# y kept in memory by feature over a sequence: short pieces out, rows with the token ahead back, and four steps in another order

## The chip, the cores and the metric

The kernel runs on the 8 cores of one Trainium2 chip. Each core has five engines that run their own instruction lists side by side and wait for each other through semaphores: TensorE (PE in the profile, matrix products), VectorE (DVE), ScalarE (ACT), GpSimd (POOL) and SyncE (SP), which here issues nearly all transfers between the core's memory and the chip's. The metric is the device time in microseconds (us) of the slowest core.

## The reference

One layer over 16 sequences of 1024 tokens with 512 features, in float32. Two of the sequences fall to each core, and no core needs another's data.

```
qkv  = x @ Wqkv.T + bqkv;  q, k = rope(rmsnorm(q)), rope(rmsnorm(k))       (16 heads of 32)
attn = linear attention: relu(q) . (sum over the sequence of relu(k) x [v, 1]), divided by its last column
h    = x + rmsnorm(attn @ Wout.T + bout);   y = layernorm(h)
xr, xk = mu * y + (1 - mu) * y_prev          (y_prev: y of the token before, zero at a sequence's start)
out  = layernorm(y + sigmoid(xr @ Wr) * (relu(xk @ Wk)**2 @ Wv))
```

The sum over the sequence means that attention of a sequence can only start when all its keys and values are there. The second half needs y by feature (features on the partitions), and with it y of the token before.

## The kernel before

A core's 2048 tokens are 16 tiles of 128 (8 a sequence) or 8 blocks of 256 (b = 0 to 7, two tiles each). Every product in float32 is made of three, from a high and a low part of each operand (`_hi`, `_lo`): ScalarE rounds the high part, VectorE or GpSimd subtracts it for the low part. Work is laid out in slots s = 0 to 32, in one program per engine, written out by hand, each engine going strictly in its program's order:

- Slots 0 to 15 make q, k and v of tile s. At s = 9 the first sequence's sums are folded with Wout (`fold_`), and from then on the slot also does attention and the output product (into `psum_o`) of tile n = s - 9: `q_transposes`, `q_high`, `q_low`, `o_bias`, `o_product`. Slot 16 folds the second sequence.
- One slot later come the rmsnorm, the residual and the layernorm of tile m = s - 10 (`o_norm`, `residual`, `h_stats`, `y_write`).
- From slot 12 on y of tile s - 12 is turned by feature. VectorE transposes 32 x 32 squares (`y_transpose`, one buffer `y_blocks`); SyncE sends the squares to a tensor `y_mid` in the chip's memory (`y_leave`, four transfers a tile) and, once they have landed, fetches them into `yT` with features on partitions (`y_return`, four transfers a tile). GpSimd copies the last column of the block before into column 0 (`token_before`, counted by `p_c`).
- Slots 16 to 32 mix and run the second half, a block over two slots. In the first slot of block b: `key_product`, receptance of one tile; in the second: value of one tile, receptance and value of the other. For block b + 1 ScalarE makes the parts with y_prev (`before_part`, eight a block, the first four for the key), VectorE adds y (`mixed`), ScalarE rounds (`mixed_high`), VectorE or GpSimd make the low part (`mixed_low`). While attention still runs (up to slot 24) the key's mix of block b + 1 stands in the second slot of b, afterwards in the first (`key_mix_ahead`).

Two orders matter below. In slot 17 ScalarE runs `q_high`, four `before_part` of block 1, then `o_bias`, and TensorE's `o_product` waits for that bias. In slot 16 SyncE issues the leave of tile 4 and then the return of block 1:

```python
                if within(s - Y_LAG, TILES) is not None:
                    y_leave(s - Y_LAG)
                if s == MIX_START:
                    for t in range(BT):
                        y_return(BT + t)
```

Names in the profile: many buffers are cut out of one tensor `area`, `wa_hi` and `wa_lo` also hold the later weights and the mixed inputs, `area_r` the squared key activation. `y_mid<-y_blocks` is the leave, `area<-y_mid` the return.

Of the kernel before, what the change touches and what calls it, by code (L numbers as in the profile page):

```python
# [28 lines left out]
F32 = mybir.dt.float32  # L29
F32R = mybir.dt.float32r  # L30

P = 128
# [6 lines left out]
Y_LAG = ATTN_LAG + 3  # L39
# [12 lines left out]
def postnorm_layer(nc, x, x_T, w_kqv, b_kqv, g_kq, w_out, b_out, g_out, w_ffn, mu_rk,  # L52
# [23 lines left out]
    Y_BACK = 16 * BT * GROUPS  # L76
# [3 lines left out]
    y_mid = nc.dram_tensor("y_mid", (TILES, GROUPS, GROUPS, SQ_SIDE, KC * SQ_SIDE), F32, kind="Internal").ap()  # L80
# [29 lines left out]
    with ctx:  # L110
# [68 lines left out]
        y_blocks = sb("y_blocks", [P, GROUPS, KC * SQ_SIDE])  # L179
# [111 lines left out]
        def _(sp):  # L291
# [19 lines left out]
            def y_leave(t):  # L311

                sp.wait_ge(d_yb, t + 1)
                for j in range(GROUPS):
                    sp.dma_start(y_mid[t, :, j], y_blocks[:, j]).then_inc(y_out, 16)
# [5 lines left out]
            def y_return(t):  # L321

                b, i = divmod(t, BT)
                sp.wait_ge(y_out, 16 * GROUPS * (t + 1))
                if b == 0:
                    sp.wait_ge(d_x, TILES)
                elif b == 1:
                    sp.wait_ge(p_kr, TILES)
                need(sp, d_m, 2 * KC * (b - 1))
                need(sp, p_c, b)  # L330
                for g in range(GROUPS):
                    first = 1 + i * P + g * SQ_SIDE
                    sp.dma_start(yT[:, b % 2, :, first:first + SQ_SIDE],  # L333
                                 y_mid[t, g].rearrange("j f (c t) -> (j f) c t", t=SQ_SIDE)).then_inc(y_back[b % 2], 16)
# [21 lines left out]
            for s in range(SLOTS):  # L356
# [18 lines left out]
                if s == MIX_START - 1:  # L375
                    for t in range(BT):
                        y_return(t)
# [6 lines left out]
                if s == MIX_START:  # L384
                    for t in range(BT):
                        y_return(BT + t)
                if s == MIX_START + 1:
                    y_return(2 * BT)
                t = within(s - MIX_START - 1, TILES)
                if s > MIX_START and within(s - Y_LAG, TILES) is not None:  # L390

                    y_return(s - Y_LAG)
# [239 lines left out]
        def _(act):  # L632
# [125 lines left out]
            def before_part(b, i):  # L758

                c = i % KC  # L760
                if i == 0:
                    act.wait_ge(y_back[b % 2], Y_BACK * (b // 2 + 1))
                    act.wait_ge(p_c, b + 1)
                    act.wait_ge(p_mu, 1)
                need(act, a_m, 2 * PAIRS * (b - 1) + i // 2 + 1)
                if i < KC:
                    need(act, d_ml, PAIRS * (b - 1) + c // 2 + 1)
                else:
                    need(act, p_ml, PAIRS * (b - 1) + c // 2 + 1)
                nc.scalar.activation((mix_k, mix_r)[i // KC][:, c], yT[:, b % 2, c, 0:BLK], ACT.Copy,  # L770
                                     scale=mu_rest[:, 1 - i // KC, c:c + 1]).then_inc(a_p, 1)
# [63 lines left out]
            for s in range(1, MIX_START):  # L835
# [26 lines left out]
                if s == TB + 1:  # L862
                    take_transposes(0)
                    take_sums(0)
                    q_squares(s)
                    for c in range(KC):
                        fold_high(0, c)
                if s > 1:
                    k_bias(s + 1)
# [4 lines left out]
                if n is not None:  # L874
                    q_high(n)
# [8 lines left out]
            for s in range(MIX_START, SLOTS - 1):  # L884
# [23 lines left out]
                elif not second:  # L908
# [7 lines left out]
                    z_write(BT * b - 2)  # L916
                    key_act(b, 1)
                    if n is not None:
                        o_squares(n)
# [3 lines left out]
                    if attn_tile(s + 1) is None:  # L923
                        if m is not None:
                            y_write(m)
                        z_write(BT * b - 1)
                    gate_of(BT * b)
                else:
# [12 lines left out]
                    if b + 1 < BLOCKS:  # L941
                        mixed_high(b + 1, 0)
                        for i in range(KC, KC + 2):
                            before_part(b + 1, i)
                        mixed_high(b + 1, 1)
# [21 lines left out]
        def _(dve):  # L967
# [107 lines left out]
            def y_transpose(t):  # L1075
# [4 lines left out]
                    y_blocks[:, :, :].rearrange("p j (c t) -> p c j t", t=SQ_SIDE),  # L1080
# [91 lines left out]
            for s in range(1, MIX_START):  # L1172
# [25 lines left out]
                if m is not None:  # L1198
                    q_scale(n + 1)
                    h_stats(m)  # L1200
                q_gain(s)
                if n is not None:
                    q_low(n)
# [6 lines left out]
            for s in range(MIX_START, SLOTS):  # L1210
                n, m = attn_tile(s), tail_tile(s)
                b, second = mix_slot(s)
                if s == MIX_START:
# [11 lines left out]
                    y_transpose(s - Y_LAG)  # L1225
# [3 lines left out]
                    for i in range(PAIRS):  # L1229
                        key_low(0, i)  # L1230
                        for c in (2 * i, 2 * i + 1):
                            mix_w_low(val_hi, val_lo, val_stage, a_val, d_val, c)
                elif b == BLOCKS:
# [51 lines left out]
        def _(pool):  # L1285
# [72 lines left out]
            def token_before(b):  # L1358
# [4 lines left out]
                if b > 0:  # L1363
                    pool.wait_ge(y_back[(b - 1) % 2], Y_BACK * ((b + 1) // 2))
                if b % SEQ_BLOCKS == 0:
                    nc.gpsimd.memset(yT[:, b % 2, :, 0:1], 0.0).then_inc(p_c, 1)
                else:
                    nc.gpsimd.tensor_copy(yT[:, b % 2, :, 0:1], yT[:, 1 - b % 2, :, BLK:BLK + 1]).then_inc(p_c, 1)
# [44 lines left out]
            for s in range(MIX_START, SLOTS):  # L1413
                m = tail_tile(s)
                b, second = mix_slot(s)
                if s == MIX_START:
                    token_before(0)
# [14 lines left out]
                elif not second:  # L1432
# [5 lines left out]
                    if b + 1 < BLOCKS:  # L1438
                        token_before(b + 1)
# [7 lines left out]
                else:  # L1447
                    if b == 0:
                        o_rms(m)
                    if b == 0:  # L1450
                        token_before(1)
# [66 lines left out]
```

## Time and profile before

| | |
|---|---|
| median of 3 runs | 356.71 us (356.61 to 356.78) |
| the profiled execution | 356.95 us, span 355.2 us on the slowest core (352.4 to 355.2 over the cores) |
| busy share of the span | PE 96%, DVE 77%, ACT 64%, POOL 49% |
| transfers | 54947 packets, 30.84 MB, mean 87 GB/s; 35585 packets under 512 B |
| leave and return of y | 64 issues each, 64 KB each |
| chain that ended last | PE 40%, DVE 26%, issue 14%, POOL 5%, SP's queue 5%, DMA 5%, ACT 3% |

The span is what the profile covers; about 1.75 us of the execution lie around it. Matmuls overlap each other, so that a busy share of PE near 100% means that none waits, and a break costs a little more than the idle time shown. In a row of the timeline the last bracket gives the idle time of the engine before that instruction and what ended it.

### The profile page before, as it was taken

The page shows a single profiled execution, that of the slowest core. Times are in us where ns is not written, and L with a number is a line of the kernel's source. Part 1 is how long each engine was busy: PE and PEld are TensorE (multiplying, and loading weights), DVE is VectorE, ACT ScalarE, POOL GpSimd, SP SyncE. Part 2 cuts the span into 40 slices and gives each one's busy share as a digit, 9 for nine tenths or more (in the row PEclk, how much of TensorE's full clock was granted, in tenths as well). Part 3 has the DMA queues.
Part 4 walks back from the last instruction along what each step waited for, and adds up shares of the span by engine and source line. Part 5 has one row for each costly group of instructions (what it writes and reads, how often), then busy time and mean ns, then how long its engine had stood idle before and what let it go on. Part 6 is the DMA issues. An engine that isn't in the chain of part 4 may idle for free.

```text
span 355.2 us, 6463 instructions; the slowest of 8 cores (352.4 to 355.2 us)
## 1 busy us (share of the span) xinstructions
PE 341.9 (96%) x2167; PEld 283.1 (80%) x2167; DVE 271.8 (77%) x472; ACT 227.0 (64%) x463; POOL 174.2 (49%) x279
## 2 busy tenths in 40 slices
PE   8999999999999999999999999999999999989992
PEld 6787888888678888888777798898988989878872
DVE  3668765555889788886889999999999576584735
ACT  4766656567665566655779667577677775565641
POOL 2026754544316676557655358284583675132411
PEclk9999999999999999999999999999999999999998
DMA  7996000111102222136514143441434323332011
GB/s 167 326 309 206 31 32 30 31 30 61 59 1 61 59 62 57 33 80 116 173 53 77 43 76 89 115 109 37 111 93 108 87 72 88 90 85 68 31 47 72
DMA packets 54947, 30.84 MB, mean 87 GB/s; under 512 B 35585, under 2 KB 44417, under 8 KB 54914
## 3 DMA queue, kind: packets, MB, share of 16 engines
q1 hardware_dynamic: 54770, 30.29, 31.8%
q8 instruction: 17, 0.28, 0.3%
q14 instruction: 16, 0.13, 0.1%
q10 hardware_dynamic: 144, 0.13, 0.1%
HBM read 22.03 MB, written 8.39 MB: 86 GB/s over the span
## 4 chain that ended last, share of the span: by engine, by line
PE 40%; DVE 26%; issue 14%; POOL 5%; SPq 5%; DMA 5%; ACT 3%; DVEq 0%; POOLq 0%; ACTq 0%
DVE area L1099 4%; DMA y_mid<-y_blocks 4%; PE psum_v L414 4%; DVE stats L1067 4%; PE psum_v L416 3%; PE psum_v L417 3%; PE psum_q L414 3%; PE psum_q L416 3%; PE psum_k L414 3%; PE psum_k L416 3%; PE psum_q L417 3%; PE psum_k L417 3%; SPq L333 3%; DVE q_prod L1031 2%; DVE area_r L1111 2%
## 5 line engine op out<-in xcount | busy, mean ns | idle before, releaser
L1290 POOL TENSOR_TENSOR area<-area 128x256 f32<-128x256 f32 x32 | 24.1, 774 | 48.4 <-DVE area L1001 48.4
L1347 POOL TENSOR_SCALAR var_eps<-mean_var 128x1 f32<-128x1 f32 x31 | 10.9, 351 | 65.5 <-DVE mean_var L1069 64.8
L414 PE MATMUL psum_q<-wa_hi,key_hi 128*128 128x256 f32 x128 | 36.9, 288 | 2.1 <-DVE wa_lo L1106 2.1
L414 PE MATMUL psum_v<-wa_hi,area_r 128*128 128x512 f32 (+1 forms) x92 | 36.7, 398 | 0.0
L417 PE MATMUL psum_q<-wa_hi,key_lo 128*128 128x256 f32 x128 | 36.2, 283 | 0.0
L416 PE MATMUL psum_q<-wa_lo,key_hi 128*128 128x256 f32 x128 | 36.2, 283 | 0.0
L416 PE MATMUL psum_v<-wa_lo,area_r 128*128 128x512 f32 (+1 forms) x92 | 35.5, 386 | 0.0
L417 PE MATMUL psum_v<-wa_hi,area_r 128*128 128x512 f32 (+1 forms) x92 | 35.5, 386 | 0.0
L1384 POOL TENSOR_TENSOR wa_lo<-area,wa_hi 128x512 fp32r<-128x512 f32 x16 | 23.1, 1465 | 20.1 <-ACT wa_hi L782 20.1
L770 ACT ACTIVATE area<-area,mu_rest 128x256 f32<-128x256 f32 x56 | 24.5, 500 | 10.6 <-DMA area<-y_mid 10.6
L1290 POOL TENSOR_TENSOR q_ring<-area 128x256 f32<-128x256 f32 x32 | 24.1, 774 | 14.5 <-DVE area L1001 14.5
L1099 DVE SCALAR_TENSOR_TENSOR area<-area,mu 128x256 f32<-128x256 f32 x64 | 26.2, 472 | 3.1 <-ACT area L770 3.1
L1342 POOL TENSOR_TENSOR h_sum<-h_sum,x_res 128x512 f32<-128x512 f32 x16 | 23.0, 1437 | 10.9 <-DVE h_sum L1062 10.9
L782 ACT ACTIVATE wa_hi<-area 128x512 fp32r<-128x512 f32 x32 | 19.6, 624 | 12.4 <-DVE area L1099 12.4
L414 PEld LDWEIGHTS psum_q<-wa_hi,key_hi 128*128 128x128 f32 x128 | 24.5, 191 | 3.4 <-issue 2.3
L414 PE MATMUL psum_o<-fold_hi,qT_hi 128*128 128x512 f32 x64 | 25.7, 401 | 0.7 <-DVE qT_lo L1056 0.7
L414 PE MATMUL psum_k<-wa_hi,area_r 128*128 128x512 f32 x64 | 25.2, 394 | 0.6 <-DVE wa_lo L971 0.6
L414 PE MATMUL psum_q<-wa_hi,area_r 128*128 128x512 f32 x64 | 25.3, 395 | 0.0
L416 PE MATMUL psum_o<-fold_lo,qT_hi 128*128 128x512 f32 x64 | 25.0, 390 | 0.0
L416 PE MATMUL psum_k<-wa_lo,wa_hi 128*128 128x512 f32 x64 | 25.0, 390 | 0.0
L417 PE MATMUL psum_o<-fold_hi,qT_lo 128*128 128x512 f32 x64 | 24.9, 390 | 0.0
L414 PE MATMUL psum_k<-wa_hi 128*128 128x512 f32 x64 | 24.9, 390 | 0.0
(188 smaller groups left out, 1038.1 us busy)
## 6 DMA issues: line engine op xcount, KB each, us to landing
area<-x_T SPq DMA_DIRECT2D x16, 256.0 KB, 2.7
x_res<-x SPq DMA_DIRECT2D x16, 256.0 KB, 3.5
y_mid<-y_blocks SPq DMA_DIRECT2D x64, 64.0 KB
area<-y_mid SPq DMA_DIRECT2D x64, 64.0 KB, 2.8
out<-area SPq DMA_DIRECT2D x15, 256.0 KB, 2.8
y<-w_kqv SPq DMA_DIRECT2D x8, 256.0 KB, 6.9
y<-w_ffn SPq DMA_DIRECT2D x6, 256.0 KB, 8.1
q_ring<-w_kqv SPq DMA_DIRECT2D x4, 256.0 KB, 8.2
```

What stands on the lines that cost most here:

```text
L333: sp.dma_start(yT[:, b % 2, :, first:first + SQ_SIDE], y_mid[t, g].rearrange("j f (c t) -> (j f) c t", t=SQ_SIDE)).then_inc(y_back[b % 2], 16)
L414: nc.tensor.matmul(psum, lhs_hi(c), rhs_hi(c), start=(c == 0 and not onto), stop=False, skip_group_check=onto)
L416: nc.tensor.matmul(psum, lhs_hi(c), rhs_lo(c), start=False, stop=False, skip_group_check=onto)
L417: last = nc.tensor.matmul(psum, lhs_lo(c), rhs_hi(c), start=False, stop=(c == KC - 1), skip_group_check=onto)
L770: nc.scalar.activation((mix_k, mix_r)[i // KC][:, c], yT[:, b % 2, c, 0:BLK], ACT.Copy, scale=mu_rest[:, 1 - i // KC, c:c + 1]).then_inc(a ...
L782: nc.scalar.activation(hi[:, c:c + 2], mix[:, c:c + 2], ACT.Copy).then_inc(a_m, 1)
L1067: nc.vector.bn_stats(stats[:, place, 0, :], src).then_inc(stats_done, 1)
L1099: nc.vector.scalar_tensor_tensor(out=mix, in0=y_part, scalar=mu[:, 1 - i // KC, c:c + 1], in1=rest, op0=ALU.mult, op1=ALU.add).then_inc(d_ ...
L1290: last = nc.gpsimd.tensor_tensor(parts[0][:, :, side], parts[1][:, :, side], parts[2][:, :, 1 - side], ALU.add)
L1342: nc.gpsimd.tensor_tensor(h_sum[:, n % 2, :], h_sum[:, n % 2, :], x_res[:, n % 2, :], ALU.add) \
L1347: nc.gpsimd.tensor_scalar(var_eps[:, place, n:n + 1], mean_var[:, place, n, 1:2], LN_EPS, None, ALU.add).then_inc(eps_added, 1)
L1384: nc.gpsimd.tensor_tensor(xr_lo[:, c], mix_r[:, c], f32(xr_hi[:, c]), ALU.subtract).then_inc(p_ml, 1)
```

## The change

`y_mid` is laid out by feature over a whole sequence: for each of 32 features of a square, each of four chunks and each of four groups, 1024 tokens in a row. The transposition writes `y_blocks` in the order chunk, group, token. A leave is again four transfers a tile, now of 32 partitions each, in pieces of 32 tokens (128 bytes). A return fetches a whole block: four transfers of 32 partitions, in rows of 257 tokens (1028 bytes) that begin one token ahead, so that GpSimd copies no token; at a sequence's start column 0 is set to zero as before, and the row has 256 tokens. A return waits for the landing of both its tiles.

Four steps stand in another order: in slot 9 `q_high` and `q_low` come earlier; in slot 16 the transposition of tile 4 stands at the end of VectorE's slot; in the slots after attention `mixed_high` of the key comes ahead of the z write and the gate; in the last block the first z write comes behind the second key activation.

```diff
-    Y_BACK = 16 * BT * GROUPS
+    Y_BACK = 16 * GROUPS
-    y_mid = nc.dram_tensor("y_mid", (TILES, GROUPS, GROUPS, SQ_SIDE, KC * SQ_SIDE), F32, kind="Internal").ap()
+    y_mid = nc.dram_tensor("y_mid", (SEQS, SQ_SIDE, KC, GROUPS, L), F32, kind="Internal").ap()
...
                 sp.wait_ge(d_yb, t + 1)
-                for j in range(GROUPS):
-                    sp.dma_start(y_mid[t, :, j], y_blocks[:, j]).then_inc(y_out, 16)
+                seq, at = divmod(t * P, L)
+                for g in range(GROUPS):
+                    first = at + g * SQ_SIDE
+                    sp.dma_start(y_mid[seq, :, :, :, first:first + SQ_SIDE],
+                                 y_blocks[g * SQ_SIDE:(g + 1) * SQ_SIDE]).then_inc(y_out, 16)
...
-            def y_return(t):
-
-                b, i = divmod(t, BT)
-                sp.wait_ge(y_out, 16 * GROUPS * (t + 1))
+            def y_return(b):
+
+                sp.wait_ge(y_out, 16 * GROUPS * BT * (b + 1))
...
                 need(sp, d_m, 2 * KC * (b - 1))
-                need(sp, p_c, b)
-                for g in range(GROUPS):
-                    first = 1 + i * P + g * SQ_SIDE
-                    sp.dma_start(yT[:, b % 2, :, first:first + SQ_SIDE],
-                                 y_mid[t, g].rearrange("j f (c t) -> (j f) c t", t=SQ_SIDE)).then_inc(y_back[b % 2], 16)
+                seq, at = divmod(b * BLK, L)
+                before = min(at, 1)
+                for j in range(GROUPS):
+                    sp.dma_start(yT[j * SQ_SIDE:(j + 1) * SQ_SIDE, b % 2, :, 1 - before:BLK + 1],
+                                 y_mid[seq, :, :, j, at - before:at + BLK]).then_inc(y_back[b % 2], 16)
...
                 if s == MIX_START - 1:
-                    for t in range(BT):
-                        y_return(t)
+                    y_return(0)
...
                 if s == MIX_START:
-                    for t in range(BT):
-                        y_return(BT + t)
-                if s == MIX_START + 1:
-                    y_return(2 * BT)
+                    y_return(1)
                 t = within(s - MIX_START - 1, TILES)
-                if s > MIX_START and within(s - Y_LAG, TILES) is not None:
-
-                    y_return(s - Y_LAG)
+                if s > MIX_START and s - Y_LAG < TILES and (s - Y_LAG) % BT == BT - 1:
+
+                    y_return((s - Y_LAG) // BT)
...
                     for c in range(KC):
                         fold_high(0, c)
+                    q_high(n)
...
                     key_act(b, 0)
-                    z_write(BT * b - 2)
+                    if b < BLOCKS - 1:
+                        z_write(BT * b - 2)
                     key_act(b, 1)
+                    if b == BLOCKS - 1:
+                        z_write(BT * b - 2)
...
+                        if b + 1 < BLOCKS:
+                            mixed_high(b + 1, 0)
                         z_write(BT * b - 1)
+                        if b + 1 < BLOCKS:
+                            mixed_high(b + 1, 1)
...
                         mix_w_low(rec_hi, rec_lo, rec_stage, a_rec, d_rec, c)
-                    y_transpose(s - Y_LAG)
                     fold_low(1)
...
                             mix_w_low(val_hi, val_lo, val_stage, a_val, d_val, c)
+                    y_transpose(s - Y_LAG)
```

VectorE in slot 16, before: behind the low parts of two receptance weights (`wa_lo<-q_ring`) stands the transposition of tile 4, ahead of the fold's low parts.

```order
L1069 BN_AGGR mean_var<-stats 128x2
L976 TENSOR_TENSOR wa_lo<-q_ring,wa_hi 128x512 x2
L1079 STREAM_TRANSPOSE y_blocks<-y 128x4x4x32
L1020 TENSOR_TENSOR fold_lo<-psum_k,fold_hi 128x512
L1020 TENSOR_TENSOR fold_lo<-psum_kv,fold_hi 128x512
L1020 TENSOR_TENSOR fold_lo<-psum_v,fold_hi 128x512
```

VectorE at the end of slot 16 in the changed kernel: `area_r` is the low part of the key activation, `wa_lo<-area` the low parts of the value weights, `h_sum` the first step of slot 17.

```order
L1060 SCALAR_TENSOR_TENSOR q_scaled<-q_ring,den 128x512
L1121 TENSOR_TENSOR area_r<-area,area_r 128x512
L986 TENSOR_TENSOR wa_lo<-area,wa_hi 128x512 x2
L1121 TENSOR_TENSOR area_r<-area,area_r 128x512
L986 TENSOR_TENSOR wa_lo<-area,wa_hi 128x512 x2
L1089 STREAM_TRANSPOSE y_blocks<-y 128x512
L1072 SCALAR_TENSOR_TENSOR h_sum<-psum_o,rms,gain_o 128x512
```

The transposition has moved behind 15 instructions of the slot, and its form on the output side is plain now.

SyncE in slots 15 and 16, before: the return of block 0 (two tiles), the receptance weights, the leave of tile 3, the value weights, the residual's x, the leave of tile 4 and the return of block 1.

```order
L333 DMA area<-y_mid 128x4x32 x8
L381 DMA y<-w_ffn 128x512 x2
L381 DMA q_ring<-w_ffn 128x512 x2
L315 DMA y_mid<-y_blocks 4x32x128 x4
L370 DMA area<-w_ffn 128x512 x4
L374 DMA x_res<-x 128x512
L315 DMA y_mid<-y_blocks 4x32x128 x4
L333 DMA area<-y_mid 128x4x32 x8
```

The same place in the changed kernel, from the return of block 0 to that of block 1:

```order
L336 DMA area<-y_mid 32x4x256 x4
L383 DMA y<-w_ffn 128x512 x2
L383 DMA q_ring<-w_ffn 128x512 x2
L318 DMA y_mid<-y_blocks 512x1x32 x4
L373 DMA area<-w_ffn 128x512 x4
L377 DMA x_res<-x 128x512
L318 DMA y_mid<-y_blocks 512x1x32 x4
L336 DMA area<-y_mid 32x4x257 x4
```

The return of block 1 stands behind tile 4's leave in both; it has four transfers where it had eight.

ScalarE in the two slots of block 6, before: four parts with y_prev for the key (of block 7), the z write (`shift,inv_std`), the gate (`psum_k`), and the high parts of the key's mix (`wa_hi`) between the other parts.

```order
L770 ACTIVATE area<-area,mu_rest 128x256 x4
L802 ACTIVATE area<-area,shift,inv_std 128x512
L798 ACTIVATE area<-psum_k 128x512
L782 ACTIVATE wa_hi<-area 128x2x256
L770 ACTIVATE area<-area,mu_rest 128x256 x2
L782 ACTIVATE wa_hi<-area 128x2x256
```

The same place in the changed kernel:

```order
L770 ACTIVATE area<-area,mu_rest 128x256 x4
L782 ACTIVATE wa_hi<-area 128x2x256
L802 ACTIVATE area<-area,shift,inv_std 128x512
L782 ACTIVATE wa_hi<-area 128x2x256
L798 ACTIVATE area<-psum_k 128x512
L770 ACTIVATE area<-area,mu_rest 128x256 x4
```

Both high parts of the key's mix now stand ahead of the gate, one of them ahead of the z write.

## Rows read from the trace of the kernel before

**Rows 1.** The page's first line:

```profile
span 355.2 us, 6463 instructions; the slowest of 8 cores (352.4 to 355.2 us)
```

**Rows 2.** Busy time by stage, core 5: TensorE, its weight load, VectorE, ScalarE, GpSimd, clock, DMA share, GB/s:

```profile
190.00:205.00 15.00, 14.35 (x64) 11.11 (x63) 14.72 (x28) 11.43 (x24) 4.66 (x9) 1.00 0.32 63
205.00:277.00 72.00, 72.00 (x410) 63.01 (x409) 70.58 (x129) 48.69 (x98) 40.32 (x64) 1.00 0.38 93
308.00:313.00 5.00, 3.70 (x20) 2.88 (x18) 2.61 (x6) 5.00 (x11) 0.00 (x0) 1.00 0.17 52
313.00:340.00 27.00, 26.20 (x157) 22.93 (x157) 17.11 (x32) 17.24 (x34) 10.21 (x14) 1.00 0.25 64
340.00:349.00 9.00, 7.85 (x45) 6.49 (x43) 5.22 (x10) 2.41 (x4) 1.85 (x5) 1.00 0.12 46
```

**Rows 3.** Timeline of TensorE in slot 9: start, duration, line, operation, idle before:

```profile
99.93 0.39 PE L416 MATMUL psum_v<-wa_lo,area_r 128*128 128x512 f32 x1
100.16 0.39 PE L417 MATMUL psum_v<-wa_hi,area_r 128*128 128x512 f32 x1
101.22 0.50 PE L414 MATMUL psum_o<-fold_hi,qT_hi 128*128 128x512 f32 x1 [0.68 <-DVE qT_lo L1056]
```

**Rows 4.** Timeline of ScalarE in slot 9:

```profile
98.81 0.60 ACT L653 ACTIVATE psum_k<-area 128x512 f32<-128x512 f32 x1 [0.82 <-DVE fold_lo L1020]
...
99.87 0.58 ACT L756 ACTIVATE qT_hi<-psum_t 128x512 fp32r<-128x512 f32 x1
```

**Rows 5.** Timeline of ScalarE in slots 26 and 30:

```profile
308.00 1.71 ACT L770 ACTIVATE area<-area,mu_rest 128x256 f32<-128x256 f32 x4 [4.39 <-DMA area<-y_mid]
...
338.03 0.82 ACT L802 ACTIVATE area<-area,shift,inv_std 128x512 f32<-128x512 f32 x1 [2.37 <-POOL shift L1355]
```

**Rows 6.** Timeline of VectorE in slot 25:

```profile
293.59 0.71 DVE L1079 STREAM_TRANSPOSE y_blocks<-y 128x512 f32<-128x512 f32 x1 [0.77 <-DMA y_mid<-y_blocks]
```

**Rows 7.** Line 333, the return's issues: time from issue to landing:

```profile
DMA to landing us min/median/max: 2.3/2.8/4.2
```

**Rows 8.** Timeline of VectorE in the last slot:

```profile
349.43 0.41 DVE L1136 TENSOR_TENSOR area<-psum_v,area 128x256 f32<-128x256 f32 x1
```

**Rows 9.** Busy time in four short stretches, columns as in rows 2:

```profile
290.60:293.00 2.40, 2.40 (x12) 2.01 (x11) 2.04 (x4) 2.40 (x7) 1.42 (x2) 1.00 0.28 80
295.00:297.00 2.00, 2.00 (x19) 2.00 (x18) 2.00 (x5) 1.14 (x2) 0.58 (x1) 1.00 0.55 86
349.00:351.50 2.50, 0.00 (x0) 0.00 (x0) 2.33 (x9) 0.81 (x1) 0.49 (x2) 1.00 0.20 77
352.20:355.00 2.80, 0.00 (x0) 0.00 (x0) 0.14 (x1) 0.28 (x1) 0.00 (x0) 0.50 0.27 94
```

**Rows 10.** Timeline of VectorE in slot 16:

```profile
186.52 0.70 DVE L1079 STREAM_TRANSPOSE y_blocks<-y 128x512 f32<-128x512 f32 x1
...
194.77 1.28 DVE L976 TENSOR_TENSOR wa_lo<-area,wa_hi 128x512 fp32r<-128x512 f32 x2
```

**Rows 11.** Timeline of SyncE in slots 15 to 17:

```profile
175.34 0.43 SPq L374 DMA_DIRECT2D x_res<-x  x1
187.25 2.25 SPq L315 DMA_DIRECT2D y_mid<-y_blocks  x4
189.63 5.16 SPq L333 DMA_DIRECT2D area<-y_mid  x8
```

**Rows 12.** Timeline of ScalarE in slot 17:

```profile
197.46 1.71 ACT L770 ACTIVATE area<-area,mu_rest 128x256 f32<-128x256 f32 x4 [2.56 <-DMA area<-y_mid]
...
199.07 0.58 ACT L653 ACTIVATE psum_o<-bias_o 128x512 f32<-128x512 f32 x1
```

**Rows 13.** Timeline of TensorE in slot 17:

```profile
199.80 0.47 PE L414 MATMUL psum_o<-fold_hi,qT_hi 128*128 128x512 f32 x1
```

**Rows 14.** Timeline of TensorE at the start:

```profile
3.23 2.33 PE L555 MATMUL psum_t<-ones_r 128*128 128x512 f32 x5
5.37 0.63 PE L405 MATMUL psum_k<-fold_hi,ones_r 128*128 128x512 f32 x1
```

More of the change, by code:

```diff
@@ L178, in postnorm_layer @@
         y = sb("y", [P, Y_RING, D])
-        y_blocks = sb("y_blocks", [P, GROUPS, KC * SQ_SIDE])
+        y_blocks = sb("y_blocks", [P, KC, GROUPS, SQ_SIDE])
         mu = sb("mu", [P, 2, KC])
@@ L762, in before_part @@
                     act.wait_ge(y_back[b % 2], Y_BACK * (b // 2 + 1))
-                    act.wait_ge(p_c, b + 1)
+                    if b == SEQ_BLOCKS:
+                        act.wait_ge(p_c, 2)
                     act.wait_ge(p_mu, 1)
@@ L873, in _ @@
                     q_squares(s)
-                if n is not None:
+                if n is not None and s != TB + 1:
                     q_high(n)
@@ L941, in _ @@
                     if b + 1 < BLOCKS:
-                        mixed_high(b + 1, 0)
+                        if n is not None:
+                            mixed_high(b + 1, 0)
                         for i in range(KC, KC + 2):
                             before_part(b + 1, i)
-                        mixed_high(b + 1, 1)
+                        if n is not None:
+                            mixed_high(b + 1, 1)
                         for i in range(KC + 2, 2 * KC):
@@ L1079, in y_transpose @@
                 nc.vector.transpose(
-                    y_blocks[:, :, :].rearrange("p j (c t) -> p c j t", t=SQ_SIDE),
+                    y_blocks[:, :, :, :],
                     y[:, t % Y_RING, :].rearrange("p (c j f) -> p c j f", j=GROUPS, f=SQ_SIDE)).then_inc(d_yb, 1)
@@ L1200, in _ @@
                     h_stats(m)
+                if s == TB + 1:
+                    q_low(n)
                 q_gain(s)
-                if n is not None:
+                if n is not None and s != TB + 1:
                     q_low(n)
@@ L1356, in mean_shift, with no_token_before @@
                                         inv_std[:, place, n:n + 1], -1.0, ALU.mult, ALU.mult).then_inc(done, 1)
-            def token_before(b):
+            def no_token_before(b):
                 if b == 0:
@@ L1362, in token_before @@
                 need(pool, d_m, 2 * KC * (b - 1))
[L1363 to L1368, printed above, removed]
+                nc.gpsimd.memset(yT[:, b % 2, :, 0:1], 0.0).then_inc(p_c, 1)
             def first_difference(i):
@@ L1416, in _ @@
                 if s == MIX_START:
-                    token_before(0)
+                    no_token_before(0)
                     first_difference(0)
@@ L1437, in _ @@
                         residual(m)
-                    if b + 1 < BLOCKS:
-                        token_before(b + 1)
+                    if b + 1 == SEQ_BLOCKS:
+                        no_token_before(b + 1)
                     if tail_tile(s + 1) is not None:
@@ L1449, in _ @@
                         o_rms(m)
-                    if b == 0:
-                        token_before(1)
                     if m is not None:
```

## The prediction, made before the changed kernel was run

> **What bounds the kernel now.** I read the page's head first, then the table by stage, then who waited where. The span is 355.2 us [rows 1], and the execution that was profiled took 356.95 us, so 1.75 us lie around the span; the median of the shown runs is 356.71, 0.24 below it. The table by stage [rows 2] is the view that matters: from 205 to 277 us TensorE is busy 72.00 of 72 us, so nothing on another engine can gain anything there. It idles 0.65 us in 190 to 205, 1.30 in 308 to 313, 0.80 in 313 to 340 and 1.15 in 340 to 349. A change of transfers and of order is worth what it takes from those idles, and costs what it adds in a place where TensorE has no slack.
>
> An idle in this table is a little less than the loss. In slot 9 the matmuls start 0.23 us apart (99.93, 100.16), and the next starts at 101.22 [rows 3]: 1.06 us later, so 0.83 are lost while the view calls 0.68 idle. I add 0.15 to 0.3 us to each break.
>
> **Part 1, slot 9: q_high and q_low ahead, minus 0.83 us.** TensorE waits at 101.22 for qT_lo [rows 3]. ScalarE stood idle for 0.82 us up to 98.81, waiting for VectorE's last fold_lo, then made two bias copies and wrote qT_hi only at 99.87 [rows 4]. With q_high moved into that idle it is done near 98.6, and qT_lo, now directly behind the fold_lo, takes its 0.7 from 98.8 on and is done near 99.5, ahead of the end of the v product at 100.39 (100.16 and 0.23). The bias copies keep their time, since the first waits for that fold_lo anyway. The whole 0.83 goes, and TensorE carries it on to slot 16.
>
> **Part 2, slots 25 to 32: minus 5.0 us.** Here ScalarE waits 4.39 us for y's return, up to 308.00 [rows 5], since SyncE goes through leave, wait for landing, return and store once per tile. After the change a block needs four return issues where it needed eight, and only every second tile waits for a landing. For block 6 I count: the transposition of tile 13, which started at 293.59 after 0.77 of waiting for the leave ahead [rows 6], over near 294; four issues of 0.6 us; landing about 2.2 later; four issues of 0.6, and landing 2.5 after those, a little under the median of 2.8, which counts from an issue's start [rows 7]. That is 303.6 where it was 308.0. ScalarE reaches that point near 303.6 itself; four parts (1.7), the mix on VectorE and two high parts (moved ahead of the z write and the gate) are done by 308.7, and the key product is due at 310.8. About 2 us of room remain, so both breaks of that block go; block 7 has more room. From start to start the four breaks between 308 and 340 come to 1.46 + 0.62 + 0.41 + 0.62 = 3.1 us: the 2.1 us that the table calls idle [rows 2] and 0.25 for each break. In the last block the z write goes behind the second key activation: it waited 2.37 us for GpSimd, up to 338.03 [rows 5], and held that activation, for whose square TensorE then waited in 340 to 349. That break, 0.8 of the 1.15 idle [rows 2] and 1.05 from start to start, goes too, since both key halves are complete by then. And VectorE, which had the last tile but one still to finish, took up the last half tile at 349.43 [rows 8], while no matmul runs from 349.0 on [rows 9] and the rest of the 1.15 idle puts TensorE's end near 348.6. With the gate earlier that tile is out of the way, and VectorE follows TensorE at once: 0.85 goes. In all 3.1 + 1.05 + 0.85 = 5.0. What is late next is the products themselves.
>
> **Part 3, slots 16 and 17: plus 6.6 us.** The transposition of tile 4 moves from 186.52 to behind the low parts of the value weights, which start at 194.77 and take 1.28 [rows 10]. That frees 0.6 us on VectorE, but what follows there (the low part of the key activation) waits for ScalarE, which does not move; of the 0.65 idle in 190 to 205 [rows 2] I take off 0.15. The price lies in SyncE's queue. It issues tile 4's leave and, behind it, block 1's return, both of whose tiles are long in memory. Before, the leave went at 187.25 and the return at 189.63, over by 194.8 [rows 11]; ScalarE waited 2.56 us for it, to 197.46, made four parts of it (1.71) and only then wrote the bias into psum_o, at 199.07 [rows 12]. TensorE's product into psum_o started at 199.80 with no idle ahead of it [rows 13], directly behind its predecessor and a tenth or two behind the bias: there is no slack to speak of. After: transposition over at 196.5; four leave issues and four return issues at 0.55 to 0.65 each (2.25 for 4, 5.16 for 8 [rows 11]) with a short gap, 5.1; landing 2.5 after the last; the four parts 1.6; bias 0.6: 206.3. TensorE is there at 199.65. Loss 6.6. Bounds: eight issues between 3.4 (0.43 each, as the load of x_res [rows 11]) and 5.2, landing between 1.9 and 3.6 after the last issue (2.3 to 4.2 from its start [rows 7]): 3.8 to 8.0. I take 6.6, since the nearest rows, y's own issues and the median landing, lie there. Queued behind the waiting parts on ScalarE is the bias; behind the waiting mix on VectorE are q_scaled and the low parts for slot 18, done some 3 us ahead of their products in my count, so the loss comes once.
>
> **Part 4, the clock after that stop: plus 2.4 us.** At the end of the program no matmul runs in 349.0 to 351.5 at a granted clock of 1.00 (2.4 GHz), and from 352.2 on it is 0.50 (1.2 GHz) [rows 9]. A stop of 6.6 us is longer than the time from the last matmul to that fall. At the start, matmuls of 512 columns go 0.43 us apart (five from 3.23 to 5.37 [rows 14]) where later they are 0.23 apart [rows 3], and thirteen went by at that pace before it changed. The same after the stop costs 13 x 0.2 = 2.6; the lower end is 0, if the clock stays. I take 2.4, near the only row there is.
>
> **The rest at nothing.** GpSimd's six copies of a token go, 0.2 to 0.7 us each on an engine half idle. The transposition now writes straight; its time of 0.70 [rows 10] is taken unchanged. Leaves become 512 pieces of 128 bytes instead of 128 of 512. While only a leave was in flight the engines' share was 0.28 at 80 GB/s, and in a stretch of returns, 128-byte pieces, 0.55 at 86 GB/s [rows 9]. So short pieces cost more engine time per byte, but a leave's 262 KB need some 3.2 us at either figure, under 1 us beyond its four issues, and I count 2.2 to 2.5 for a landing. The Trainium skill (DMA: Bandwidth & Descriptors, section on why a DMA increments its semaphore by 16) says that a transfer uses the largest number of engines up to 16 that divides the outer sizes on both sides. By it the leave before ran on 4 engines (outer size 4) and runs on 16 after; the 0.28 agrees, and landings could be up to 1 us shorter than I count, part 3 a loss of 5.6 and the sum 358.7; I keep to the rows.
>
> **Sum.** 356.95 - 0.83 - 5.0 - 0.15 + 6.6 + 2.4 = 359.97; less 0.24 to stand beside the median: 359.7 us, slower by 0.8%.
>
> **Rivals.**
> (a) Short queue: the eight issues go at 0.43 us and the return lands in 2 us, so the stop in slot 17 stays near 3.8 us and the clock does not fall. Then -6.0 + 3.8 = 354.5. It ends faster whenever stop and clock together stay under 6.0. For it: the x_res load's issue took 0.43, and rows at the end show the clock standing through 2.5 us without a matmul [rows 9]. Against it: y's own issues took 0.55 or more on average [rows 11].
> (b) The stop is as long as I say, but the clock stays up or its fall is short: -6.0 + 6.6 + 0.3 gives 357.6, at the border of no change. Against it: the end of the program.
> (c) Small writes are slow. The Trainium skill (DMA: Bandwidth & Descriptors, Specifications) says that below 512 bytes an engine reads, modifies and writes. This trace has no 128-byte piece written to memory, only into SBUF. As a mechanism of this kernel: if each piece took twice what a piece of 512 bytes takes by the row of the leave (4.5 engines busy at 80 GB/s, 0.029 us a piece, so 0.058), 2048 pieces on 16 engines need 7.4 us a tile, 4.9 beyond their issues. Slot 17's stop grows by 4.9, and in the tail about 2.5 us come back over blocks 6 and 7: 367. On the other figure, 0.013 us a piece (0.55 of 16 engines at 86 GB/s), nothing changes.
>
> **Chances.** The forecast with its own spread (357.4 to 362) 0.70; (a) 0.13; (b) 0.09; (c) 0.08. What a measurement here can tell from no change is 0.2%, 0.7 us: 356.0 to 357.4. So faster 0.14, same 0.08, slower 0.78. Range: the low end takes the short stop with little of the clock (3.8 and 1.5: 356.0), the high end a stop of 8.0, a clock of 2.6 and a tail that gives 3.5 only (362.8); outside lie most of (a) and (c).
>
> **What would show it.** TensorE's idle before the psum_o product of slot 17 with ScalarE's bias as releaser, ScalarE's wait for y before the parts of block 1 of some 8 us where it was 2.56, matmuls of 512 columns 0.43 apart behind it, and a granted clock under 1.00 in that stretch. No wait for y over 1 us in the tail, no idle before the psum_o product of slot 9, and VectorE's last half tile directly behind TensorE. If the wait at block 1 is under 4 us, part 3 is wrong; if TensorE still idles in the tail, part 2 is.

## The result: 1.5% slower, and the profile after

The changed kernel took 362.4 us (median) where the kernel before took 356.75 beside it: 1.015 times as long, 95% interval 1.0127 to 1.0172. 359.7 was forecast, range 356.0 to 362.8. Executions in which cores of one die ran longer at a lower clock, two of the changed kernel's six and one of the other's, are left out of the ratios. The execution profiled after took 362.02 us, 5.07 more than the one before.

The head of the page after, and its table by stage (core 5; columns as in [rows 2]):

```profile
span 360.1 us, 6411 instructions; the slowest of 8 cores (358.6 to 360.1 us)
PE 342.2 (95%) x2167; PEld 284.0 (79%) x2167; DVE 271.3 (75%) x472; ACT 229.5 (64%) x463; POOL 171.9 (48%) x273
```

```profile
190.00:205.00 15.00, 8.66 (x38) 6.32 (x36) 9.60 (x17) 4.20 (x8) 1.77 (x2) 0.92 0.33 70
205.00:212.00 7.00, 4.64 (x11) 3.70 (x12) 6.40 (x14) 5.35 (x12) 1.72 (x3) 0.50 0.04 8
212.00:315.00 103.00, 103.00 (x581) 90.16 (x581) 89.22 (x164) 72.08 (x140) 55.33 (x88) 1.00 0.38 92
315.00:355.00 40.00, 39.52 (x231) 34.98 (x229) 23.85 (x48) 24.30 (x44) 13.55 (x21) 1.00 0.17 54
```

Time is lost in one place and won in the others that the change was made for. Between 190 and 205 TensorE is busy 8.66 of 15 us (before, 0.65 idle [rows 2]), and from 205 to 212 it works at a granted clock of 0.50. From 212 to its last matmul it does not stop: the idles of the tail in [rows 2] are gone (40.00 less 39.52 is the stretch behind the last matmul, which ends at 354.5).

TensorE and ScalarE in slot 17, SyncE in slots 16 and 17 (start, duration, line, operation, idle before and its releaser), the counterparts of [rows 11 to 13]:

```profile
198.85 0.39 PE L416 MATMUL psum_k<-wa_hi,wa_lo 128*128 128x512 f32 x1
207.36 0.77 PE L413 MATMUL psum_o<-fold_hi,qT_hi 128*128 128x512 f32 x1 [8.12 <-ACT psum_o L652]
207.92 0.63 PE L415 MATMUL psum_o<-fold_lo,qT_hi 128*128 128x512 f32 x1
208.35 0.63 PE L416 MATMUL psum_o<-fold_hi,qT_lo 128*128 128x512 f32 x1
```

```profile
205.02 1.71 ACT L770 ACTIVATE area<-area,mu_rest 128x256 f32<-128x256 f32 x4 [10.76 <-DMA area<-y_mid]
206.63 0.58 ACT L652 ACTIVATE psum_o<-bias_o 128x512 f32<-128x512 f32 x1
```

```profile
196.07 2.54 SPq L318 DMA_DIRECT2D y_mid<-y_blocks  x4
198.72 2.46 SPq L336 DMA_DIRECT2D area<-y_mid  x4
201.22 0.57 SPq L377 DMA_DIRECT2D x_res<-x  x1
```

This is the chain of part 3 of the prediction: the leave starts at 196.07 where it started at 187.25, the return is queued behind it, ScalarE waits 10.76 us for it where it waited 2.56, and the bias that TensorE needs comes at 206.63. The product starts at 207.36; without a stop it would have at 199.08 (0.23 behind 198.85). That is 8.28 us lost, and the matmuls behind it go 0.43 us apart (207.92 to 208.35) where 0.23 is usual.

The clock over that stop (columns as in [rows 2]):

```profile
199.30:201.20 1.90, 0.00 (x0) 0.00 (x0) 0.44 (x3) 0.00 (x0) 0.00 (x0) 1.00 0.53 118
201.20:202.50 1.30, 0.00 (x0) 0.00 (x0) 0.00 (x0) 0.00 (x0) 0.00 (x0) 0.99 0.59 169
202.50:204.00 1.50, 0.00 (x0) 0.00 (x0) 0.00 (x0) 0.00 (x0) 0.00 (x0) 0.50 0.85 133
204.00:207.30 3.30, 0.00 (x0) 0.00 (x0) 1.74 (x5) 2.28 (x6) 0.00 (x0) 0.50 0.18 63
```

No matmul started after 198.85; from 202.5 the granted clock stood at half (1.2 GHz), and it came back near 212.7. The twelve matmuls of that product took 5.26 us, from start to start of the next product, where 2.72 is usual. The other places that [rows 3, 5, 8] showed, now: TensorE in slot 9, ScalarE in the tail (block 7's parts), VectorE at the end.

```profile
100.25 0.39 PE L416 MATMUL psum_v<-wa_hi,area_r 128*128 128x512 f32 x1
100.47 0.39 PE L413 MATMUL psum_o<-fold_hi,qT_hi 128*128 128x512 f32 x1
```

```profile
329.10 1.72 ACT L770 ACTIVATE area<-area,mu_rest 128x256 f32<-128x256 f32 x4 [0.47 <-DMA area<-y_mid]
```

```profile
352.57 0.18 DVE L1079 BATCH_NORM_AGGREGATE mean_var<-stats 128x2 f32<-128x6 f32 x1
353.22 0.42 DVE L1146 TENSOR_TENSOR area<-psum_o,area 128x256 f32<-128x256 f32 x1 [0.47 <-PE psum_o L416]
```

Slot 9 has no idle ahead of psum_o, and VectorE waits for TensorE at the end instead of the other way round. The only wait of ScalarE for y left in the tail on this core is 0.47 us. On cores 2, 3 and 6 single ones take 1.09 to 1.33 us, more than the 1 us that the prediction named, but TensorE does not stop for them: from the product of slot 24 to the last product it needs 62.3 us on all eight cores, where it needed 64.7 to 66.6 before.

### The profile page after: what moved, and what is told of

Read it like the earlier page. It is cut to its first block, busy times and chain, and to the rows that moved or that the text cites. A ratio compares the mean times of both kernels' runs of the same rounds, so it can differ in the third digit from the quotient of the medians.

```text
span 360.1 us, 6411 instructions; the slowest of 8 cores (358.6 to 360.1 us)
## 1 busy us (share of the span) xinstructions
PE 342.2 (95%) x2167; PEld 284.0 (79%) x2167; DVE 271.3 (75%) x472; ACT 229.5 (64%) x463; POOL 171.9 (48%) x273
## 4 chain that ended last, share of the span: by engine, by line
PE 75%; issue 9%; DVE 5%; POOL 4%; ACT 3%; DMA 2%; SPq 1%; POOLq 0%; ACTq 0%; DVEq 0%
PE psum_q L413 7%; PE psum_q L416 7%; PE psum_q L415 7%; PE psum_k L413 6%; PE psum_k L416 6%; PE psum_k L415 6%; PE psum_v L413 5%; PE psum_v L416 5%; PE psum_v L415 5%; PE psum_o L413 4%; PE psum_o L415 4%; PE psum_o L416 4%; PE psum_t L500 2%; PE psum_kv L413 2%; PE psum_kv L416 2%
## 5 line engine op out<-in xcount | busy, mean ns | idle before, releaser
L1359 POOL TENSOR_SCALAR var_eps<-mean_var 128x1 f32<-128x1 f32 x31 | 9.9, 319 | 65.9 <-DVE mean_var L1079 64.8
L413 PE MATMUL psum_o<-fold_hi,qT_hi 128*128 128x512 f32 x64 | 26.6, 415 | 8.1 <-ACT psum_o L652 8.1
L1121 DVE TENSOR_TENSOR area_r<-area,area_r 128x512 fp32r<-128x512 f32 x16 | 14.4, 901 | 16.3 <-ACT area L793 16.3
L415 PE MATMUL psum_o<-fold_lo,qT_hi 128*128 128x512 f32 x64 | 25.9, 405 | 0.0
L416 PE MATMUL psum_o<-fold_hi,qT_lo 128*128 128x512 f32 x64 | 25.9, 404 | 0.0
L415 PE MATMUL psum_k<-wa_lo,area_r 128*128 128x512 f32 x64 | 24.9, 390 | 0.0
## 6 DMA issues: line engine op xcount, KB each, us to landing
area<-y_mid SPq DMA_DIRECT2D x24, 128.5 KB, 3.2
```

What stands on the lines that cost most here:

```text
L413: nc.tensor.matmul(psum, lhs_hi(c), rhs_hi(c), start=(c == 0 and not onto), stop=False, skip_group_check=onto)
L415: nc.tensor.matmul(psum, lhs_hi(c), rhs_lo(c), start=False, stop=False, skip_group_check=onto)
L416: last = nc.tensor.matmul(psum, lhs_lo(c), rhs_hi(c), start=False, stop=(c == KC - 1), skip_group_check=onto)
L1121: nc.vector.tensor_tensor(uT_lo[:, 2 * i:2 * i + 2], act_u[:, i], f32(uT_hi[:, 2 * i:2 * i + 2]), ALU.subtract).then_inc(d_ul, 1)
L1359: nc.gpsimd.tensor_scalar(var_eps[:, place, n:n + 1], mean_var[:, place, n, 1:2], LN_EPS, None, ALU.add).then_inc(eps_added, 1)
```

## Experiments

All times are medians; each ratio is to the kernel before on the same chip (356.75 beside the changed kernel, 357.9 to 358.4 on the other three chips, so ratios are compared across chips, not times). The kernel before has a profile from the first chip alone, so a sum counted from that profile can miss a ratio by more than 1 us.

**Transposition back at its old place.**

```diff
+                    y_transpose(s - Y_LAG)
                     fold_low(1)
...
-                    y_transpose(s - Y_LAG)
                 elif b == BLOCKS:
```

> The changed kernel with one part undone: tile 4's transposition stands again ahead of the fold's low parts in slot 16; layout and the other order changes stay. Theory (the late transposition holds up SyncE's leave, the return of block 1 is queued behind it, and the stop of 8.3 us in slot 17 together with 2.5 us of half clock behind it are its price): both go, 362.4 - 8.3 - 2.5 + 0.1 = 351.7 us, TensorE starts slot 17's psum_o product near 199.1 with no idle, granted clock 1.00 throughout. Rival (the new layout's return is slow by itself: its landing took 3.84 us behind its last issue): a stop of 1 to 3 us stays in slot 17, 353 to 355. Rival (the stop comes from something else that is new): 360 or more.

351.48 us, ratio 0.9825 (0.98 to 0.9849). SyncE and ScalarE (core 0), and TensorE:

```profile
186.80 2.57 SPq L318 DMA_DIRECT2D y_mid<-y_blocks  x4
189.47 2.50 SPq L336 DMA_DIRECT2D area<-y_mid  x4
```

```profile
196.62 1.71 ACT L770 ACTIVATE area<-area,mu_rest 128x256 f32<-128x256 f32 x4 [2.20 <-DMA area<-y_mid]
198.24 0.58 ACT L652 ACTIVATE psum_o<-bias_o 128x512 f32<-128x512 f32 x1
```

```profile
199.06 0.39 PE L416 MATMUL psum_k<-wa_hi,wa_lo 128*128 128x512 f32 x1
199.29 0.39 PE L413 MATMUL psum_o<-fold_hi,qT_hi 128*128 128x512 f32 x1
```

Stop and half clock are both gone, and with them the whole loss. That one line of order is its cause.

**The return ahead of the leave, transposition still late.**

```diff
+                if s == MIX_START:
+                    y_return(1)
                 if within(s - Y_LAG, TILES) is not None:
                     y_leave(s - Y_LAG)
-                if s == MIX_START:
-                    y_return(1)
```

> The changed kernel with SyncE issuing block 1's return ahead of tile 4's leave; the transposition stays late. Theory (SyncE's queue is the link): the return needs only tiles 2 and 3, so it goes at about 189.5 and lands near 195; no stop, clock 1.00, 351.5 us, equal to the kernel with the transposition moved back within 0.3. Rival (VectorE's order is the price, since the transposition late on VectorE delays its other work): little gain, 358 or more. The changed kernel itself took 362.4.

351.52 us, ratio 0.9823 (0.9798 to 0.9848). SyncE (core 4):

```profile
176.27 2.51 SPq L336 DMA_DIRECT2D area<-y_mid  x4
196.58 2.59 SPq L318 DMA_DIRECT2D y_mid<-y_blocks  x4
```

The return went at 176.27, earlier than the 189.5 I expected, as nothing it waits for is late. VectorE's order is the same as in the changed kernel, and there is no stop: the link is SyncE's queue. These two versions beat both kernels.

**The late transposition alone, in the kernel before.** The transposition's move, on the old layout.

> The kernel before (old layout) with one change alone: tile 4's transposition moved behind the value weights' low parts in slot 16. Theory (SyncE's queue): behind the late leave stand eight return issues instead of four, so ScalarE gets block 1 about 2.6 us later than in the changed kernel by the issues (eight take 5.2, four 2.5) and about 1.2 earlier by the landing (2.7 here before, 3.84 there): bias near 208, stop of 9 to 10 us, clock 2.5: 357 + 9.5 + 2.5 = 369 us. Rival (the move is harmless without the new transfers): 357 to 359. Rival (the stop is the new layout's): no stop over 2 us.

367.99 us, ratio 1.0261 (1.0239 to 1.0283), 9.6 us over the kernel before beside it; I had expected 12. TensorE (core 7):

```profile
200.17 0.39 PE L417 MATMUL psum_k<-wa_hi,wa_lo 128*128 128x512 f32 x1
210.02 0.77 PE L414 MATMUL psum_o<-fold_hi,qT_hi 128*128 128x512 f32 x1 [9.47 <-ACT psum_o L653]
```

The stop is 9.62 us (210.02 less 200.40) with half clock behind it. Both rivals fall. On core 7 the last product starts 11.1 us later than in the first profile of the kernel before: 9.7 at the product of slot 17, 2.5 for the clock, less 1.1 in the tail. That 1.1 I had left out: a late TensorE leaves y more time to return, and of the breaks between 308 and 340 (2.8 us on this core before) 1.7 stay. The rest of the distance to 12 lies in the kernel before, which ran 1.6 us slower on this chip than beside the changed kernel.

**Layout alone; order alone.** All four order changes undone on the new layout; and the three order changes other than the transposition, on the old layout.

> The new layout of y in memory and its transfers with all four order changes undone (instruction order as before). Theory: the four breaks between 308 and 340 came from waiting for the return, and four issues for a block in place of eight take them away without the order changes: 356.7 - 3.1 = 353.6, and up to 0.85 more if VectorE's last tiles come earlier; slot 9's break (0.8) and the last block's (1.05) stay. Rival (the breaks go because the high parts were moved ahead of the z write): 356.5, no change. Rival (rows of 1028 bytes and pieces of 128 bytes are slower): over 357.

> The kernel before with three of the order changes (slot 9; the high parts ahead of the z write; the z write behind the second key activation in the last block), old layout, transposition at its old place. Theory: slot 9 gives 0.5 (0.83 less what slot 16 takes back), the last block 1.05 to 1.9, and of the 3.1 us of breaks between 308 and 340 most stays, since ScalarE still waits over 4 us for y's return: 356.7 - 0.5 - 1.5 - 0.5 = 354.2. Rival (the order alone takes the breaks): 351.7, and the layout brings nothing.

Layout alone 355.33 us, ratio 0.9935 (0.9919 to 0.9951). Order alone 354.1, ratio 0.989 (0.9862 to 0.9918). The gains, 2.8 and 4.1 us, add up to 6.9, against 6.7 for the version with both. That order alone came out at its expected 354.2 is luck in part: 2.5 us of gain were expected, the profiles show 2.8 (spans of 355.2 and 352.4), and the rest of the 4.1 lies in the kernel before, slower on this chip. Layout alone missed its 353.6 by 1.7: two of the four breaks stay (0.9), and its slowest core reaches slot 17's product 0.7 later than the kernel before does in its first profile (200.52 against 199.80). The tail by stage, layout alone (core 3), order alone on its slowest core (7), and order alone on core 5:

```profile
308.00:313.00 5.00, 5.00 (x30) 4.38 (x29) 2.72 (x5) 4.22 (x9) 0.00 (x0) 1.00 0.15 56
313.00:340.00 27.00, 25.84 (x152) 22.36 (x151) 16.15 (x31) 16.85 (x31) 10.29 (x13) 1.00 0.22 59
```

```profile
308.00:313.00 5.00, 3.91 (x23) 3.05 (x22) 4.04 (x8) 5.00 (x12) 0.00 (x0) 1.00 0.21 52
313.00:340.00 27.00, 25.84 (x153) 22.67 (x152) 17.85 (x34) 17.37 (x33) 9.84 (x15) 1.00 0.25 67
```

```profile
308.00:313.00 5.00, 5.00 (x34) 4.57 (x33) 4.43 (x10) 4.82 (x10) 0.00 (x0) 1.00 0.24 51
313.00:340.00 27.00, 27.00 (x156) 23.88 (x155) 16.30 (x31) 17.18 (x33) 10.85 (x17) 1.00 0.24 65
```

The layout takes block 6's breaks (308 to 313), but two of block 7 stay, 0.29 and 0.62 us from start to start, and the last block's 1.05. Order alone takes the last block's on every core, but on core 7 none of the four between 308 and 340 (1.06, 0.52, 1.13, 0.51). On cores 4 and 5 it takes all of them: there ScalarE had y for block 6 at 304.95 and 306.18, on core 7 at 307.85. From the product of slot 24 to the last product TensorE needs 62.3 us on those two cores and 63.5 to 65.6 on the other six; with the layout alone 64.3 to 64.5 on all; with both 62.3 on all. So the order would do where y is back early enough, and only both together clear the tail on every core, and so on the slowest. How the layout does it is seen in SyncE's queue, before (core 5) and with the layout alone (core 3):

```profile
296.10 0.60 SPq L319 DMA_DIRECT2D out<-area  x1
296.75 2.40 SPq L315 DMA_DIRECT2D y_mid<-y_blocks  x4
302.84 2.53 SPq L333 DMA_DIRECT2D area<-y_mid  x4
```

```profile
294.33 2.54 SPq L318 DMA_DIRECT2D y_mid<-y_blocks  x4
298.46 2.46 SPq L336 DMA_DIRECT2D area<-y_mid  x4
```

Tile 13's leave no longer stands behind the return and the store of tile 12 (it goes 2.4 us earlier), and it lands 1.6 us behind its last issue (296.87 to 298.46) where it took 3.7 (299.15 to 302.84). SyncE's waits for landed leaves over the whole program (engine, line, releaser: us in total, times, longest), before and in the changed kernel (core 5 of each):

```profile
SPq L333 <- DMA y_mid<-y_blocks: 30.1, 12, 3.9
```

```profile
SPq L336 <- DMA y_mid<-y_blocks: 9.8, 7, 1.6
```

**Clock kept up through the stop.** In slot 17, ahead of the psum_o product:

```diff
+                    if b == 0:
+                        pe.wait_ge(a_u, 1)
+                        for _ in range(32):
+                            nc.tensor.matmul(psum_u[0][:, :], ones_r[:, 0:P], ones_r[:, :], start=True, stop=True)
```

> The changed kernel with 32 idle matmuls of 512 columns on TensorE in slot 17 ahead of the psum_o product, into a bank that nobody reads before it is begun anew; they fill about 7.3 of the 8.3 us stop. Theory (the half clock behind the stop is a price of its own, 2.5 us): the psum_o product starts as late as in the changed kernel but its matmuls go 0.23 apart, granted clock 1.00: 362.4 - 2.5 = 359.9. Rival (the slow matmuls are slow for another reason, the transfers at the same time for one): 362.4, matmuls 0.43 apart as before.

362.39 us, ratio 1.0102 (1.0072 to 1.0132). TensorE, and the stretch of that product (columns as in [rows 2]), core 3:

```profile
199.18 7.46 PE L629 MATMUL psum_q<-ones_r 128*128 128x512 f32 x32
208.34 0.47 PE L413 MATMUL psum_o<-fold_hi,qT_hi 128*128 128x512 f32 x1 [1.69 <-ACT psum_o L656]
208.65 0.39 PE L415 MATMUL psum_o<-fold_lo,qT_hi 128*128 128x512 f32 x1
208.87 0.39 PE L416 MATMUL psum_o<-fold_hi,qT_lo 128*128 128x512 f32 x1
```

```profile
208.20:213.00 4.80, 4.67 (x21) 3.91 (x22) 4.76 (x11) 4.53 (x10) 2.53 (x5) 1.00 0.05 7
```

With the same transfers beside it the product runs at full pace at a granted clock of 1.00, so the slow matmuls go with the clock and not with the transfers. From that product's start to the start of the last product of the program it takes 143.02 to 143.09 us on the seven cores where the clock stayed up, and the changed kernel needs 144.5 to 145.7 on its eight: the clock costs 1.5 to 2.6 us. The total gains only about 1.7 (1.0102 against 1.015, with intervals that touch) where I had expected 2.5. The trace shows two reasons: on core 5, the slowest, the clock fell all the same (its product took 4.26 us), and the leave's four issues took 2.95 to 3.45 us on all cores instead of 2.5 to 2.6, so the stop itself was longer. Why they did is open.

**Why the return lands late.** Four versions of the changed kernel and one repeat of it. The load of x_res held back until the return has landed:

```diff
+                    if s == MIX_START + 1:
+                        sp.wait_ge(y_back[1], Y_BACK)
                     sp.dma_start(x_res...
```

> The changed kernel with SyncE holding slot 17's load of x_res back until block 1's return has landed. Theory C (the return landed 3.84 us behind its last issue because that load's packets ran beside it): landing about 2.6 behind the last issue, stop about 7.1, 362.4 - 1.2 = 361.2. Rival R (the rows of 1028 bytes, which begin 4 bytes ahead of a boundary, are slow by themselves): landing stays at 3.5 or more, 362.4.

Block 1's rows without the token ahead (`before = min(at, 1) if b != 1 else 0`, the memset widened to its place):

> The changed kernel with block 1's return in rows of 1024 bytes from a boundary of 1024, without the token ahead (its place holds zeros, so the first token of block 1 is mixed with zeros). Theory C (the load beside it): landing stays near 3.8, 362.4. Rival R (the odd rows): landing near 2.6, 361.2.

Rows further apart (`GROUPS, L + 80` in y_mid's shape), and the return in halves (two transfers of `KC // 2` chunks for each j):

> The changed kernel with y's rows in memory 4416 bytes apart instead of 4096 (80 unused places behind each sequence). The landing took 3.7 us on average with and without the load beside it and hardly less with even rows (3.5). Theory A (rows 4096 bytes apart make some packets of the return wait: single ones took up to 1.4 us where the usual one takes 0.047): no packet of the return over 0.3 us, landing 2.8, 1 us faster than the changed kernel. Rival S (four issues of 128 KB each have more left to move behind the last issue than eight of 64 KB): landing 3.7, no change in time.

> The changed kernel with each of the return's four transfers cut into two of 64 KB, eight issues a block as before the change. Rival S (size behind the last issue): last issue 2.5 us later, landing 2.8 behind it, stop 1.6 longer: 364. Theory A (packets that wait): landing stays near 3.7, stop 2.5 longer: 365. In the tail the extra issues cost a further 0 to 3 us, if the breaks between 308 and 340 come back with eight issues.

> The changed kernel once more, beside the two that change its transfers: 1.015 times the kernel before; over the eight cores the return's last issue to ScalarE's first part takes 3.4 to 4.1 us, as in its first profile (mean 3.7).

Block 1's return in slot 17, means over eight cores, from SyncE's and ScalarE's timelines (us). I call the time from the end of the last issue to ScalarE's first part the landing:

| version | ratio to before (95%) | issues take | last issue's end to first part | first issue to first part |
|---|---|---|---|---|
| before, 8 issues of 64 KB | | 5.22 | 2.35 | 7.6 |
| late transposition alone, 8 of 64 KB | 1.0261 | 5.22 | 2.88 | 8.1 |
| changed kernel, 4 of 128.5 KB | 1.015 (1.0127 to 1.0172) | 2.48 | 3.70 | 6.2 |
| the same, repeated | 1.0143 (1.0128 to 1.0158) | 2.48 | 4.04 | 6.5 |
| transposition back | 0.9825 | 2.48 | 4.08 | 6.6 |
| layout alone | 0.9935 | 2.48 | 4.23 | 6.7 |
| load held | 1.0121 (1.0094 to 1.0149) | 2.48 | 3.59 | 6.1 |
| rows of 1024 bytes | 1.0122 (1.0104 to 1.0139) | 2.48 | 3.50 | 6.0 |
| rows 4416 bytes apart | 1.0145 (1.0126 to 1.0164) | 2.48 | 3.99 | 6.5 |
| halves, 8 of 64 KB | 1.0141 (1.0117 to 1.0166) | 3.83 | 2.85 | 6.7 |

Neither the load, nor the odd rows, nor the spacing is the cause: the landing stays at 3.5 to 4.1, a repeat alone moves it by 0.3, and the intervals of the ratios overlap. It is as long where no stop follows (transposition back, layout alone). Cut in halves the return lands 2.85 behind its last issue, as rival S said, but its eight issues took 3.83 and not 5.2, so the block arrived only 0.2 later than in the repeat and the time did not move (363.36 against 363.15; I had expected 364). The block's 514 KB arrive 6 to 6.7 us behind the first issue, however they are cut; counted from the last issue, the landing only shows what is then left to move. What limits those bytes is open: usual packets take 0.047 us, and the engines are not full (0.59 in 201.2 to 202.5; 0.85 behind it with the load of x_res beside the return, but 0.59 on the same core with that load held back), yet the longest packet of the block's 512 rows took 0.6 to 1.9 us on each core. The Trainium skill (DMA: Bandwidth & Descriptors, section Latency and other measured facts) gives 0.2 us on average and 2 us at high load for an access to HBM, the chip's memory. The long packets lie within that, but no run here shows what they wait for.

## Why the prediction was right in direction and 2.7 us short

Against its own sum for the profiled execution (359.97) the run took 362.02.

- **Part 1, slot 9:** right. psum_o starts 0.75 earlier (100.47 against 101.22) with no idle ahead. At slot 16, 0.37 is lost: the start of tile 7's psum_o lies 7.97 to 8.00 us behind that of tile 6 on all cores after, and 7.63 before on core 5. This is no effect of the change: before, cores 4 and 5 alone had 7.63 and the other six 7.97 or more. I had read one core and called what it shows the kernel. In the slots on either side of it 0.17 each is won, where I had counted 0.15 in all.
- **Part 2, tail, minus 5.0:** right in sum. From the value product ahead of block 6's break to the last product's start: 41.62 us before (305.39 to 347.01), 37.46 after (315.45 to 352.92), 4.16 less; from there to the span's end 8.15 before and 7.17 after. Together 5.1. ScalarE's block 6, forecast for 303.6, came at 303.85 with the layout alone and 303.60 with the transposition back. Block 7, though, had less room than block 6, not more: with the layout alone two of its breaks stay. One thing came easier than counted: the leaves of the tail land 1.6 to 1.8 us behind their last issue (core 5), where the four that SyncE waited for before took 2.7 to 3.7 and I counted 2.2. The rule of the Trainium skill that I cited and set aside (DMA: Bandwidth & Descriptors, section Why a DMA increments its semaphore by 16 and not by 1) points this way. No run separates it from the rest of the new form, the pieces of 128 bytes and the queue without a return and a store ahead of the leave.
- **Part 3, plus 6.6:** the chain is the one that I named, as the rows of slot 17 and the first two experiments show; the size is where the forecast failed. The mis-sized term is the landing, 2.5 behind the last issue, which measured 3.84 on core 5, outside the 1.9 to 3.6 that I gave. I took it from rows of 64 KB issues [rows 7] for a transfer that carries twice as much in half as many issues: I credited the shorter issue time in full and let the bytes cost nothing. Issues and gap (5.1), parts and bias came as counted. Of the 1.7 us that are missing in part 3, the landing makes 1.34. Another 0.15 is the step from the bias to the product, seen in the rows and left out of the sum, and 0.12 a slip: TensorE, early by what slot 9 gave, was there at 199.08, not 199.65, while the transposition was over only 0.45 earlier than counted; the rest is rounding. The low bound of 3.8 was a slip too: with 1.7 less for the issues and 0.6 less for the landing, 6.6 becomes 4.3, and the low end of the range 356.5.
- **Part 4, plus 2.4:** right on the slowest core: 5.26 for the product instead of 2.72 (2.5). That the fall would come was read well from the end of the program. The size came near by luck: it was the count of slow matmuls at the start, and over the cores the clock cost 1.5 to 2.6, as it stood at half for 6.8 or 10.2 us.
- **Rivals:** (a) fell with the issues at 0.62 us each and a landing of 3.84. (b) fell with the clock. (c) fell: the 128-byte pieces written to memory took 13 ns a packet (median), as those read before, and the leaves landed sooner.

On core 5 the difference to the forecast is thus 1.7 in part 3, 0.2 between slots 9 and 17 (0.37 lost, 0.34 won where 0.15 was counted), 0.1 each in parts 1 and 4, 0.1 around the span, less 0.1 in the tail: 2.1 us, about the 2.05 between 362.02 and 359.97. The remaining 0.6 to the median is that the profiled execution was the fastest of its kernel; I had taken 0.24 off for the kernel before, whose profiled one was slower than the median.

## What to carry to other kernels

When an instruction moves later on one engine, follow what its completion releases in a DMA queue, and what stands behind that in the queue though it doesn't depend on it: here a transfer ready for 20 us waited behind one that was not. Put the ready one ahead. Size a transfer from its first issue and by its bytes, and when issues are merged take no landing from rows of smaller ones. And read a break on every core before calling it the kernel's: what one change removes on two cores can stay on the slowest.

## What the runs showed of the hardware that I had not expected

- Cutting a return's transfers in halves cost 1.35 us of issue for the block, not 2.5: 0.48 us an issue against 0.62; the old return of as many bytes, in 128-byte pieces, took 0.65 each.
- In the tail, a leave that writes 2048 pieces of 128 bytes landed 1.6 to 1.8 us behind its last issue; one of 512 pieces of 512 bytes took 2.7 to 3.7 (core 5).
- In the changed kernel the clock came back from half level 6.8 us after its fall on two cores and 10.2 us after on the other six. Stops of 7.9 to 8.6 us cost the two 1.5 and 1.7 us behind them, the other six 2.0 to 2.6.
